# A four-block graph kernel on eight cores: two column vectors spread along the partitions by DMA through device memory in place of TensorE products

**Profile.** How to read it: one execution, slowest core, us unless ns; L and a number is a source line. 1 busy time by engine, 2 the same in 40 slices (tenths; PEclk the granted TensorE clock), 3 DMA queues, 4 the chain that set the end, 5 groups by cost and what they waited for, 6 DMA issues and landing times.

```text
span 502.4 us, 6546 instructions; the slowest of 8 cores (501.4 to 502.4 us)
## 1 busy us (share of the span) xinstructions
PE 489.3 (97%) x2338; PEld 407.0 (81%) x2338; DVE 303.0 (60%) x819; ACT 224.4 (45%) x472; POOL 36.5 (7%) x67
## 2 busy tenths in 40 slices
PE   6999999999999999999999999999999999999996
PEld 3788999889899899898898987788886446877895
DVE  5968545454464554654544668766666477854576
ACT  5733222222162221352221513576556992676774
POOL 0000000000030000310001300300000002110004
PEclk9999999999999999999999999999999999999999
DMA  6503111201101102011000000005003100000001
GB/s 150 167 4 80 43 43 42 43 1 43 42 0 43 42 14 61 13 42 43 0 2 0 1 0 1 1 2 167 0 1 82 24 1 1 2 29 14 0 1 43
DMA packets 15345, 16.18 MB, mean 32 GB/s; under 512 B 1104, under 2 KB 10960, under 8 KB 15312
## 3 DMA queue, kind: packets, MB, share of 16 engines
q1 hardware_dynamic: 15312, 15.76, 12.3%
HBM read 14.70 MB, written 0.52 MB: 30 GB/s over the span
## 4 chain that ended last, share of the span: by engine, by line
PE 87%; DVE 7%; ACT 2%; POOL 1%; issue 1%; DMA 1%; SPq 0%; POOLq 0%; DVEq 0%; ACTq 0%
PE banks L1572 16%; PE banks L1573 16%; PE banks L1574 16%; PE banks L1814 6%; PE banks L1704 5%; PE banks L1706 5%; PE banks L1705 5%; PE banks L1601 4%; PE banks L2009 1%; PE banks L1964 1%; PE banks L1990 1%; DMA adj_rows<-in_adj 1%; PE banks L1567 1%; PE banks L1854 1%; ACT wide L820 1%
## 5 line engine op out<-in xcount | busy, mean ns | idle before, releaser
L1574 PE MATMUL banks<-Eh,Vl 128*128 128x384 f32 x192 | 64.3, 335 | 0.0
L1572 PE MATMUL banks<-Eh,Vh 128*128 128x384 f32 x192 | 64.3, 335 | 0.0
L1573 PE MATMUL banks<-El,Vh 128*128 128x384 f32 x192 | 64.2, 335 | 0.0
L1574 PE MATMUL banks<-Mh,xl 128*128 128x512 f32 x128 | 50.1, 391 | 0.0
L1572 PE MATMUL banks<-Mh,xh 128*128 128x512 f32 x128 | 50.1, 391 | 0.0
L1573 PE MATMUL banks<-Ml,xh 128*128 128x512 f32 x128 | 50.0, 391 | 0.0
L1038 DVE TENSOR_TENSOR S<-banks,Cb 128x256 f32<-128x256 f32 x64 | 27.1, 423 | 37.4 <-PE banks L1574 37.4
L525 ACT ACTIVATE S2h<-S 128x512 fp32r<-128x512 f32 (+1 forms) x19 | 10.7, 565 | 80.5 <-DVE xn L1040 80.5
L587 ACT ACTIVATE xn<-xn,znm,zrs 128x128 f32<-128x128 f32 x64 | 26.4, 483 | 34.6 <-DVE znm L1013 34.6
L525 ACT ACTIVATE Vh<-banks 128x512 fp32r<-128x512 f32 x32 | 19.2, 599 | 45.5 <-PE banks L1574 45.5
L854 DVE TENSOR_TENSOR Vl<-banks,Vh 128x512 fp32r<-128x512 f32 x32 | 22.1, 691 | 27.8 <-ACT Vh L525 27.8
(11 more groups left out here) (276 smaller groups left out, 1062.1 us busy)
## 6 DMA issues: line engine op xcount, KB each, us to landing
xs<-in_x SPq DMA_DIRECT2D x16, 256.0 KB, 2.9
xsT<-in_xT SPq DMA_DIRECT2D x16, 256.0 KB, 3.7
LW<-in_lw SPq DMA_DIRECT2D x4, 512.0 KB, 8.0
adj_rows<-in_adj SPq DMA_DIRECT2D x4, 256.0 KB, 5.8
adjT<-in_adjT SPq DMA_DIRECT2D x1, 1024.0 KB, 9.5
adjm<-in_adj SPq DMA_DIRECT2D x1, 1024.0 KB, 7.7
spare<-xn SPq DMA_DIRECT2D x16, 32.0 KB, 1.8
early<-in_later SPq DMA_DIRECT2D x1, 384.0 KB, 9.1
```

What stands on the lines that cost most here:

```text
L1572: pe.matmul(dst, lh, rh, start=(k == 0), stop=False)
L1573: pe.matmul(dst, lh, rl, start=False, stop=False)
L1574: mm = pe.matmul(dst, ll, rh, start=False, stop=(k == len(pairs) - 1))
```

**Timings so far.**

| what | value |
|---|---|
| time, median of 3 runs | 504.41 us (504.14 to 504.57) |
| profiled execution, its own time / its span | 504.26 us / 502.4 us |
| spans of the 8 cores | 501.4 to 502.4 us |
| mean granted TensorE clock, both dies | 0.997 and 0.999 |
| PE busy | 489.3 us, 97% of the span |
| DVE busy | 303.0 us, 60% |
| ACT busy | 224.4 us, 45% |
| share of PE in the chain that ended last | 87% |
| L1671, the first spread | 8 matmuls of 128x128, 275 ns median, 29.4 to 30.2 us |
| L1730, the second spread | 8 matmuls of 128x128, 275 ns median, 91.4 to 92.2 us |
| L1003, reads the second spread | 4 instructions on DVE, 742 ns median, 296.6 to 306.1 us |
| load of `kept`, 277 KB, issue and landing | issued at 10.4 us, 10.2 us to landing |
| loads of one row onto 128 partitions (`bg1r`) | four, 7.1 to 8.4 us to landing |
| store of 32 KB (`spare<-xn`), median to landing | 1.8 us |

**Task.**

```python
# block 0: eight Euler steps
h = x @ fc_in_w.T + fc_in_b
for _ in range(8):
    ax = einsum('nm,bmd->bnd', adj, h)
    h = h + 1/8 * (sigmoid(alpha)[:, None] * 0.5 * (ax - h) + h @ w_eff - h + x0)

# block 1: a graph convolution with two batch norms
A = adj + eye
deg  = A.sum(0) + A.sum(1) - diagonal(A)
dinv = rsqrt(deg)
A_hat = A * dinv[:, None] * dinv[None, :]
agg = einsum('nm,bmd->bnd', A_hat, features)
out = batchnorm(relu(batchnorm(agg @ W1.T + b1)) @ W2.T + b2)
# block 2: causal attention; block 3: two graph layers, then windowed LSTMs
```

**Change tried.** A device memory tensor `bounce` and an SBUF tile `rowb` are added. SyncE stores each column there, 4 bytes at a time, waits for it, and loads it back onto all 128 partitions: the first when the row sums are ready, the second ahead of the load of batch 8. The eight TensorE products and their semaphore are gone, and VectorE reads `rowb` in place of PSUM.

```diff
+        bounce = nc.dram_tensor("bounce", (2, N), F32, kind="Internal").ap()
+        rowb = sb("rowb", [P, 2, N], F32, s0)
@@ block.sync
+            def spread_row(k, column, name):
+                sp.dma_start(bounce[k, :].rearrange("(t p) -> p t", p=P), column, allow_slow_non_contiguous=True).then_inc(s[name], 16)
+                sp.wait_ge(s[name], 16)
+                sp.dma_start(rowb[:, k, :], bounce[k, :].partition_broadcast(P)).then_inc(s[name], 16)
+            sp.wait_ge(s["u_cp"], 1)
+            spread_row(0, urow[:, 0, :], "u_row")
             for n in range(2, B):
+                if n == 2 * GB:
+                    sp.wait_ge(s["d_inv"], 1)
+                    spread_row(1, dg[:, 5, :], "d_rowb")
@@ block.vector
-            dve.wait_ge(s["u_mm"], 1)
+            dve.wait_ge(s["u_row"], 32)
             for t in range(NT):
                 dve.wait_ge(s["u_cp"], t + 1)
-                dve.tensor_tensor_reduce(adj[:, t, :], Mn[:, t, :], ps[:, 3, :], 1.0, 0.0, ALU.mult, ALU.add,
+                dve.tensor_tensor_reduce(adj[:, t, :], Mn[:, t, :], rowb[:, 0, :], 1.0, 0.0, ALU.mult, ALU.add,
                                          urow[:, 1, t:t + 1]).then_inc(s["u_cp"], 1)
@@ def scaled_adjacency(t)
-                    dve.wait_ge(s["d_rowb"], 1)
+                    dve.wait_ge(s["d_rowb"], 32)
-                dve.scalar_tensor_tensor(A1[:, t, :], adjT[:, t, :], dg[:, 5, t:t + 1], ps[:, 0, :],
+                dve.scalar_tensor_tensor(A1[:, t, :], adjT[:, t, :], dg[:, 5, t:t + 1], rowb[:, 1, :],
                                          ALU.mult, ALU.mult).then_inc(s["d_a1"], 1)
@@ block.tensor
-                        if n == 0 and r == 1:
-                            pe.wait_ge(s["u_cp"], 1)
-                            pe.wait_ge(s["e_sum"], EI)
-                            for t in range(NT):
-                                mm = pe.matmul(ps[:, 3, t * P:(t + 1) * P], urow[:, 0, t:t + 1].to_broadcast([P, P]),
-                                               ident[:, :], start=True, stop=True)
-                            mm.then_inc(s["u_mm"], 1)
-                if g == 1:
-                    pe.wait_ge(s["w_cp"], 2)
-                    pe.wait_ge(s["d_inv"], 1)
-                    for t in range(NT):
-                        mm = pe.matmul(ps[:, 0, t * P:(t + 1) * P], dg[:, 5, t:t + 1].to_broadcast([P, P]),
-                                       ident[:, :], start=True, stop=True)
-                    mm.then_inc(s["d_rowb"], 1)
@@ after groups(euler)
+            pe.wait_ge(s["w_cp"], 2)
             pe.wait_ge(s["d_lo"], NT)
```

More of the change, by code:

```diff
@@ L295, in build @@
             p_dve p_pe p_act e_mm e_acc e_sum e_hi e_lo e_b w_split w_mm w_cp
-            m_sig m_c m_tr m_raw m_row mn_hi mn_lo m_mm m_hi m_lo u_mm u_cp c_b
+            m_sig m_c m_tr m_raw m_row mn_hi mn_lo m_mm m_hi m_lo u_row u_cp c_b
             x_hi x_lo v_mm v_hi v_lo g_mm g_ev s2_hi s2_lo eu_mm eu_sum eu_hi eu_lo
```

**Forecast.** The prediction took TensorE to bound the kernel: two spreads removed at 0.89 us each give 1.8 us, and 504.41 less 1.8 is 502.6 us, with the DMA round trips hidden. It predicted 502.7 us, range 501.9 to 503.9.

**Outcome.** Slower: a run takes 1.0% more time than it did.

| what | before | after |
|---|---|---|
| time, median | 504.41 us | 509.32 us |
| ratio of the times, 95% interval | | 1.0101 (1.0089 to 1.0113) |
| profiled execution, its own time / its span | 504.26 / 502.4 us | 510.55 / 508.7 us |
| spans of the 8 cores | 501.4 to 502.4 us | 505.6 to 508.7 us |

The change makes the kernel 4.9 us slower; 1.7 us less was forecast. The page of after, core 3: its span, its first line of busy times, PE and PEclk in 40 slices of 12.7 us, and the chain's shares by line.

A forecast was written before the change was run, and what follows sets the result against it.

The forecast's parts named there:

- TensorE bounds the kernel: Where both spreads stand, TensorE is busy throughout the stretches read between 36 and 300 us, at full clock.
- each spread removed is worth some 0.9 us: The first spread holds the chain for 0.89 us; the second, eight matmuls at the same 275 ns median, is priced alike.
- the first round trip would end near 26 to 31 us: SyncE and DMA queue: behind the load of kept, landing at about 20.6 us, store and load end near 26 to 31.
- priced from the 1.8 us of a 32 KB one: First column's store: 1.8 us for a 32 KB store of small pieces, guessed more for 512 pieces of 4 bytes.
- The limit, a start of VectorE by 31.5 us: Low part of M cubed's first tile: VectorE starting at 31.5 us costs nothing, as TensorE asks for it near 41 us.
- The way to the other side: Column store crawls or queues; row lands near 35 us, VectorE 3.5 us too late: 506.1 us; slower given 0.08.
- the second spread has 200 us of slack: The second spread's DMA round trip has some 200 us before it is needed.

**Why the prediction was wrong.**

The forecast was 502.7 us, from 1.8 us of TensorE products removed and a DMA round trip that would end in time. It measured 509.32.

- That TensorE bounds the kernel, and that each spread removed is worth some 0.9 us, held, though the two stretches that it was read from, 36 to 60 and 250 to 300 us, hold neither spread. With only the second spread moved to the DMA, cores spanned 501.1 us for 501.9; with both moved and the columns stored in 16-byte pieces, 500.1 us, and the kernel took 502.4 us.
- That the first round trip would end near 26 to 31 us is the step that failed. The store of the column was priced from the 1.8 us of a 32 KB one, with a few microseconds more for small pieces and queueing; it took 10.1 to 16.0 us over the cores, and VectorE could start only at 34.7 to 37.3 us. The row behind the price, `spare<-xn` of the kernel before, is moreover a copy within SBUF and no store to device memory. The kernel's real stores there (`out`, 64 and 192 KB) landed in 1.6 and 2.0 us, so the right rows would have given the same price: what no row showed was a store in 4-byte pieces.
- The limit, a start of VectorE by 31.5 us, was up to a microsecond too generous: VectorE's start less TensorE's wait gives 30.5 to 31.1 us on the eight cores. A start at 34.7 us held TensorE up for 4.0 us, one at 37.3 us for 6.3.
- The main cause is the layout of the store, not its bytes or its place in the queue: 512 pieces of 4 bytes written side by side into 2 KB. On the slowest core its packets were through before 20 us, and the semaphore came at 31.5. With the same 512 pieces set 64 bytes apart the store ended in 3.0 to 5.9 us and the kernel took 503.02 us; with 1 MB less ahead in the queue the store still took 8.1 to 19.3 us.
- The way to the other side that the prediction named, a row landing near 35 us, is what happened, and it was given little chance. Its price of 506.1 us left out the clock, and on the slowest core the row came 2 us later still. During the wait the granted clock fell to 0.50, the lower of the two levels (1.2 GHz for 2.4), and the 12 matmuls behind it took 4.8 us in place of 2.7 on the slowest core. With TensorE kept busy during its wait by five products that nothing reads, a core that resumed at 45.4 us, as it did without them, ended those 12 matmuls 1.5 us sooner. The time is set by the slowest core, whose store and wait are the longest.
- That the second spread has 200 us of slack held: its store took up to 19.1 us, 19.7 with only this spread moved, and no engine waited for it.

The Trainium skill, "DMA: Bandwidth & Descriptors", section "Anatomy of one DMA — SWDGE (gpsimd) path", describes a DMA issued through GpSimd, where the stores here are issued by SyncE. It puts most of a fixed cost of about 2.0 us in the confirmation that the last write has landed in the target memory, and says of making sure of it before the semaphore: "This can cause a surprisingly long delay especially when the write target is HBM." (HBM is the device memory.) The trace of the slowest core agrees on where the time lies, between the last packet and the semaphore, but measures over 11 us there, not 2, when the pieces are adjacent.

The Trainium skill, "TensorE: Matmul & The Clock Gate", section "Part 1: The HAM clock gate", has an idle TensorE fall to 1.2 GHz until activity releases it; the 0.50 behind a wait of 5.4 us, and the full clock, 1.00, behind a wait that unread products had cut to 1.2 us, agree.

Open: why neighbouring 4-byte writes are slow to be confirmed. The trace narrows it. In the changed kernel the row lands on both cores of a pair (0 and 1, 2 and 3, and so on) 4.7 to 6.6 us behind the end of the pair's later store, wherever the trace has its landing: core 0's second load took 15.5 us, core 1's, issued 9.6 us later, 6.6. Each core has 16 DMA engines of its own, so something that the two cores share seems to be held up, which speaks for the memory's side. That is read off the times alone, if the spans of the two cores start together, and no run had the store on one core of a pair only. Between 4 and 64 bytes no spacing was tried, and the run with 16-byte pieces changed number and size together.

**What to carry to other kernels.**

A column stored to device memory to be read back as a row is priced by its semaphore, not by its bytes or packets: adjacent 4-byte pieces took 8 to 20 us, where 16-byte pieces or pieces 64 bytes apart took 2 to 7. From the issue of the store to the landing of the row, the round trip with adjacent 4-byte pieces took 19 to 26 us. So take it only where the slack is over 26 us, or store wider pieces if the consumer can take the row in the order that this gives (8 to 12 us for the round trip). Pieces spaced 64 bytes apart are stored as fast, but reading them back was not measured. Take the slack from the trace as the consumer's latest start. When the consumer is late, add to TensorE's wait what its clock loses behind it.

**What the runs showed of the hardware that was not expected.**

- Stores of 2 KB as 512 adjacent 4-byte pieces: 8.1 to 19.8 us from issue to the next step, also with nothing else on the queue (19.2 us), with the packets through in the first few microseconds. The same pieces 64 or 512 bytes apart: 3.0 to 6.0 us.
- The same store varies twofold between cores of one execution (9.5 to 19.1 us for the second column).
- A load of one stored row onto 128 partitions took 5.4 to 15.5 us in the changed kernel. It lands on both cores of a pair nearly together, 4.7 to 6.6 us behind the later of their two stores, so one core's slow store seems to delay its neighbour's load. A row of adj was loaded the same way in 3.0 to 3.7 us.
